# Moving the linear-attention branch into the edge stage of a graph, mixing and experts kernel

### What does this kernel compute?

```python
# graph branch, 4 heads of 64
h = xn @ W
e = leaky_relu(a_src[src] + a_dst[dst], 0.2)           # a loop edge for each node is added
alpha = exp(e - m[dst]) / sum over the target
gat = relu(layernorm(segment_sum(h[src] * alpha, dst) + bias + xn) * ln_gamma + ln_beta)
# mixing branch, 8 heads of 32
q, k, v = rmsnorm(xn) @ w_qkv;  q, k = elu(q) + 1, elu(k) + 1
kv = sum over nodes of k outer v;  z = 1 / (q . sum of k + 1e-6)
hh = xn + (q kv z) @ w_out + b_out
mix = hh + rmsnorm(hh) * w_norm2
x = x + gat + mix
# experts: top 2 of 8 by a router, gelu(xn2 @ W1[e] + b1[e]) @ W2[e] + b2[e]
x = x + weighted sum of the two experts on xn2 = layernorm(x)
```

### What does the change do?

Keys, values, queries and their sum leave `project`, which keeps the turned tiles in a new tensor `turned`, and leaves h plus the bias in the resident `sums`, which are no longer cleared; it loads and stores by chunks of seven tiles, and its loops are unrolled. The edge stage makes k, v and q of one tile every two pairs, from pair 4 on, and then the mixing branch (`attend`, `divide`, `turn_heads`, `project_out`) of one tile every 2 or 3 pairs, from pair 214 on. On each engine these steps stand ahead of the pair's own. Their buffers are single or double; `ps_tgt` goes from two buffers to one. Each node's own edge is weighed in place (`own_row`). Targets are loaded by group, 128 KB each, instead of six groups at once. The plan's tables go through DRAM and come back on 61 partitions. `combine` keeps three steps and `join` six, each on seven tiles but for the statistics, all on VectorE, with two ScalarE operations a tile in `join`; GpSimd has no work there.

```diff
+    s.big = sb("big", [P, TILES * ROW])
+    s.sums = s.big[:, :].rearrange("p (t d) -> p t d", d=ROW)
...
+def in_turn(steps, lag, count):
+
+    for n in range(count + max(lag)):
+        for k, step in enumerate(steps):
+            if 0 <= n - lag[k] < count:
+                step(n - lag[k])
+
...
+                def store(c):
+                    sp.wait_ge(rT_ready, (c + 1) * CHUNK)
+                    sp.dma_start(s.turned[c * P:(c + 1) * P, :], rT[:, c % 2, :, :].rearrange("p t d -> p (t d)")).then_inc(turned_stored[c % 2], 16)
+                    sp.wait_ge(h_ready, (c + 1) * CHUNK)
+                    sp.wait_ge(cols_ready, 2 * (c + 1) * CHUNK)
+                    sp.dma_start(s.node_rows[c * CHUNK * P:(c + 1) * CHUNK * P, :].rearrange("(t p) d -> p t d", p=P),
+                                 s.sums[:, c * CHUNK:(c + 1) * CHUNK, :]).then_inc(h_stored, 16)
...
+                for c in range(CHUNKS):
+                    if c + X_RING < CHUNKS:
+                        load(c + X_RING)
+                    store(c)
...
+                def evacuate(t):
+                    v.wait_ge(h_psum, t + 1)
+                    v.scalar_tensor_tensor(s.sums[:, t, 0:D], ps_h[:, t % 2, 0:D], h_scale[:, t:t + 1], bias_b[:, :],
+                                           ALU.mult, ALU.add).then_inc(h_ready, 1)
...
-                v.memset(s.kv[:, :, :], 0.0).then_inc(kv_parts, 1)
-                v.wait_ge(kv_parts, 1)
-                for j in range(4):
-                    a, b = MF * j, MF * (j + 1)
-                    v.tensor_copy(s.kv[a:b, :, a:b], acc[a:b, :, a:b]).then_inc(kv_parts, 1)
-                    v.tensor_copy(s.kv[a:b, :, P + j:P + j + 1], acc[a:b, :, P:P + 1]).then_inc(kv_parts, 1)
+                for t in range(CHUNK, 3 * CHUNK):
...
+                def normalise(t):
+                    act.wait_ge(scaled, 2 * (t // CHUNK + 1))
+                    if t >= R_RING:
+                        act.wait_ge(rT_psum, t - R_RING + 1)
+                    act.activation(r[:, t % R_RING, :], x_tile(t), ACT.Identity,
...
+                def project_h(t):
+                    if t == 0:
+                        pe.wait_ge(w_ready, 4 * C)
+                    pe.wait_ge(rT_ready, t + 1)
+                    if t >= 2:
+                        pe.wait_ge(h_ready, t - 1)
+                        pe.wait_ge(cols_ready, 2 * (t - 1))
+                    for c in range(C):
+                        mm = pe.matmul(ps_h[:, t % 2, 0:WIDE], rT[:, t // CHUNK % 2, t % CHUNK, c * P:(c + 1) * P], w_ext[:, c, :],
+                                       start=(c == 0), stop=(c == C - 1))
+                    mm.then_inc(h_psum, 1)
+
+                in_turn([transpose_r, project_h], [0, 2], TILES)
...
-                v.memset(s.big[:, :], 0.0).then_inc(shifted, 1)
...
+KV_FIRST = 4
+KV_AT = {KV_FIRST + 2 * t: t for t in range(TILES)}
+KV_END = KV_FIRST + 2 * TILES
+MIX_FIRST = KV_END + 14
+MIX_AT = {MIX_FIRST + t * (PAIRS - 12 - MIX_FIRST) // TILES: t for t in range(TILES)}
...
         reach_parts = sb("reach_parts", [P, TILES, PARTS, 2 * GH], BF16)
...
+        def in_pairs(steps, lag, at=()):
+            for n in range(PAIRS + max(lag)):
+                for table, late, step in at:
+                    if n - late in table:
+                        step(table[n - late])
+                for k, step in enumerate(steps):
+                    if 0 <= n - lag[k] < PAIRS:
+                        step(n - lag[k], (n - lag[k]) % PAIR_RING)
...
+                def fetch_targets(q):
+                    j = q % RING
+                    sp.dma_start(targets[:, j, :], s.dst_row[q * SPAN:(q + 1) * SPAN, :].rearrange("n o -> (n o)").partition_broadcast(P))\
+                      .then_inc(targets_in[j], 16)
...
+                def own_row(n, j):
+
+                    if n < TILES:
+                        own = s.sums[:, n, 0:D].rearrange("p (h f) -> p h f", h=GH)
+                        v.tensor_tensor(own, own, self_w[:, n, :].unsqueeze(2).to_broadcast([P, GH, GF]), ALU.mult).then_inc(self_set, 1)
+
...
+                def elu(t):
+                    u = t % 2
+                    v.wait_ge(expd, t + 1)
+                    if t >= 2:
+                        v.wait_ge(acc_done, t - 1)
+                        v.wait_ge(q_stored[u], 16 * (t // 2))
+                    v.scalar_tensor_tensor(keys[:, u, :], ps_kv[:, 0:D], 0.0, exps[:, 0:D], ALU.max, ALU.add).then_inc(keys_ready, 1)
+                    v.scalar_tensor_tensor(q_out[:, u, :], ps_q[:, 0:D], 0.0, exps[:, D:2 * D], ALU.max, ALU.add).then_inc(q_ready, 1)
...
+                in_pairs([own_row, one_hot, fold, add_sum, score, leaky, weigh, look_up], [0, 1, 2, 6, 2, 2, 3, 0],
+                         [(KV_AT, 2, elu), (KV_AT, 6, keep_kv), (MIX_AT, 2, divide), (MIX_AT, 6, measure)])
...
+                def exponents(t):
+                    u = t % 2
+                    act.wait_ge(kv_psum, t + 1)
+                    if t >= 1:
+                        act.wait_ge(q_ready, t)
+                    act.activation(exps[:, 0:D], ps_kv[:, 0:D], ACT.Relu, scale=-1.0).then_inc(bounded, 1)
+                    act.activation(exps[:, D:2 * D], ps_q[:, 0:D], ACT.Relu, scale=-1.0).then_inc(bounded, 1)
+                    act.wait_ge(ones_set, 1)
+                    if t >= 2:
+                        act.wait_ge(acc_done, t - 1)
+                    act.activation(values[:, u, :, 0:P], ps_kv[:, D:2 * D].rearrange("p (c n) -> p c n", c=C), ACT.Copy).then_inc(v_ready, 1)
+                    if t == TILES - 1:
+                        act.activation(values[:, u, :, P:P + 1], s.valid[:, t:t + 1].unsqueeze(2).to_broadcast([P, C, 1]), ACT.Copy).then_inc(v_ready, 1)
+                    act.wait_ge(bounded, 2 * t + 2)
+                    act.activation(exps, exps, ACT.Exp, scale=-1.0).then_inc(expd, 1)
...
+                def copy_headsT(t):
+                    act.wait_ge(headsT_psum, t + 1)
+                    if t >= 1:
+                        act.wait_ge(out_psum, t)
+                    act.activation(headsT, ps_turn, ACT.Copy).then_inc(headsT_ready, 1)
...
+                in_pairs([bound, copy_hot, weights, store_blank], [1, 0, 1, 0],
+                         [(KV_AT, -3, load_rT), (KV_AT, 1, exponents), (KV_AT, 3, store_q),
+                          (MIX_AT, -3, load_mix), (MIX_AT, 0, normalise), (MIX_AT, 2, store_xn), (MIX_AT, 3, copy_headsT),
+                          (MIX_AT, 5, copy_hh), (MIX_AT, 6, store_hh)])
...
+                def kv_and_q(t):
+                    u = t % 2
+                    pe.wait_ge(rT_in[u], 16 * (t // 2 + 1))
+                    if t >= 1:
+                        pe.wait_ge(keys_ready, t)
+                        pe.wait_ge(q_ready, t)
+                        pe.wait_ge(v_ready, t)
+                    for c in range(C):
+                        pe.matmul(ps_kv[:, :], rT[:, u, c * P:(c + 1) * P], s.wq[:, c, D:3 * D], start=(c == 0), stop=(c == C - 1))
+                    for m in range(C):
+                        for c in range(C):
+                            mm = pe.matmul(ps_q[:, m * P:(m + 1) * P], s.wq[:, c, m * P:(m + 1) * P], rT[:, u, c * P:(c + 1) * P],
+                                           start=(c == 0), stop=(c == C - 1))
+                    mm.then_inc(kv_psum, 1)
...
+                def accumulate(t):
+                    u = t % 2
+                    pe.wait_ge(keys_ready, t + 1)
+                    pe.wait_ge(v_ready, t + 1 + (t == TILES - 1))
+                    for m in range(C):
+                        mm = pe.matmul(acc[:, m, :], keys[:, u, m * P:(m + 1) * P], values[:, u, m, :],
+                                       start=False, stop=(t == TILES - 1), skip_group_check=True)
+                    mm.then_inc(acc_done, 1)
...
+                def project_out(t):
+                    u = t % 2
+                    if t == 0:
+                        pe.wait_ge(weights_in, 32)
+                    pe.wait_ge(xn_ready, t + 1)
+                    if t >= 1:
+                        pe.wait_ge(hh_ready, t)
+                    pe.matmul(ps_out, s.ident[:, :], xn[:, u, :], start=True, stop=False)
+                    pe.matmul(ps_out, s.ones[0:1, :], bout[0:1, :], start=False, stop=False)
+                    pe.wait_ge(headsT_ready, t + 1)
+                    for c in range(C):
+                        mm = pe.matmul(ps_out, headsT[:, c * P:(c + 1) * P], wo[:, c, :], start=False, stop=(c == C - 1))
+                    mm.then_inc(out_psum, 1)
+
+                pe.wait_ge(blank_set, 2)
+                pe.matmul(ps_acc[:, 0:D], s.ident[:, :], blank[:, 0, 0:D], start=True, stop=False, skip_group_check=True)
+                pe.matmul(ps_acc[:, D:C * (P + 1)], s.ident[:, :], blank[:, 0, D + 1:D + 1 + C], start=False, stop=False, skip_group_check=True)
+                in_pairs([turn_hot, target_scores, sum_pair], [0, 0, 3],
+                         [(KV_AT, 2, accumulate), (KV_AT, 0, kv_and_q),
```

(126 more changed lines are left out.)

975 lines of the change are left out of this document (446 added, 529 removed).

### Where does the old version spend its time?

The page is one execution under the profiler, slowest core; times in us unless marked ns, Lnnn a source line. Parts: engine busy times, 40 slices in busy tenths (PEclk is TensorE's granted clock), DMA queues, the critical chain, the costliest instruction groups (busy, mean ns, idle before and its releaser), DMA issues. The chain is left out here.

```text
span 5645.9 us, 79324 instructions
## 1 busy us (share of the span) xinstructions
PE 3160.7 (56%) x17248; PEld 2551.0 (45%) x17249; DVE 2758.2 (49%) x6993; ACT 1168.7 (21%) x3323; POOL 2541.6 (45%) x2690
## 2 busy tenths in 40 slices
PE   4997254545455555556565655540044300599998
PEld 3775133434344444444454444430023200599998
DVE  6554443434444444445454666678832400355554
ACT  2443011111111111111121111113322100133332
POOL 3000466666656666666665422224400066444444
PEclk9998676777777777777787755555555555799999
DMA  4111244444434434343433322233311143344443
GB/s 133 59 57 57 85 121 116 121 116 116 115 112 114 118 109 120 110 122 110 119 102 94 89 90 90 90 90 123 123 45 38 43 163 116 85 71 71 71 71 59
DMA packets 367615, 543.14 MB, mean 96 GB/s; under 512 B 65388, under 2 KB 299964, under 8 KB 367278
## 3 DMA queue, kind: packets, MB, share of 16 engines
q0 software_dynamic: 114496, 265.49, 19.3%
q1 hardware_dynamic: 205214, 227.03, 13.0%
q10 hardware_dynamic: 47728, 48.55, 2.5%
HBM read 396.24 MB, written 145.82 MB: 96 GB/s over the span
## 5 line engine op out<-in xcount | busy, mean ns | idle before, releaser
L1009 POOL DMA_INDIRECT rows<-node_rows,index x1564 | 1609.0, 1029 | 961.3 <-SPq L974 490.9
L1154 PE MATMUL ps_sum<-msg,hot 128*128 128x260 f32 x3904 | 1267.5, 480 | 1056.1 <-DVE big L1093 911.3
L1154 PEld LDWEIGHTS ps_sum<-msg,hot 128*128 128x128 f32 x3904 | 884.2, 238 | 1224.8 <-issue 1071.5
L1066 DVE TENSOR_REDUCE e<-ps_tgt 128x32 f32<-128x96 f32 x488 | 123.4, 253 | 1196.4 <-remote 1062.4
L1084 DVE TENSOR_TENSOR msg<-rows,msg 128x1024 f32<-128x1024 f32 x488 | 599.6, 1229 | 17.0 <-issue 2.7
L1102 ACT ACTIVATE hot<-ps_hot 128x512 f32<-128x512 bf16 x488 | 289.2, 593 | 1445.9 <-DMA found<-in_dst_dram,probe 1029.3
L1860 POOL DMA_INDIRECT out_dram<-big,x_rows x204 | 351.2, 1722 | 439.7 <-DVE big L1952 393.2
L1886 PEld LDWEIGHTS x_ps_hT<-x_rowsT,x_w_now 128*128 128x128 f32 x3264 | 397.9, 192 | 11.5 <-DVE x_w_now L1930 1.1
L1886 PE MATMUL x_ps_hT<-x_rowsT,x_w_now 128*128 128x128 f32 x3264 | 399.0, 276 | 0.7 <-DVE x_w_now L1930 0.7
L1895 PE MATMUL x_ps_out<-w,x_actT 128*128 x1632 | 386.0, 379 | 0.5 <-ACT x_actT L1911 0.5
L1925 DVE COPY x_rowsT<-x_ps_t 128x256 f32<-128x256 f32 x204 | 86.6, 424 | 584.8 <-PE x_ps_t L1876 583.7
(11 more groups left out here) (272 smaller groups left out, 4999.0 us busy)
## 6 DMA issues: line engine op xcount, KB each, us to landing
targets<-dst_row SPq DMA_DIRECT2D x66, 768.0 KB
expert_in<-c_blank ACTq DMA_DIRECT2D x51, 520.0 KB
x_rows<-expert_in SPq DMA_DIRECT2D x204, 130.0 KB
rows<-node_rows,index POOLq DMA_INDIRECT x1564
node_rows<-h_out SPq DMA_DIRECT2D x98, 132.0 KB
h_row<-node_rows SPq DMA_DIRECT2D x98, 132.0 KB
queries<-q_out SPq DMA_DIRECT2D x98, 128.0 KB, 1.7
q_in<-queries SPq DMA_DIRECT2D x98, 128.0 KB
```

Of the source, the lines that this page charges most:

```text
L1009: g.indirect_dma_start(rows[:, j, k, :], None, s.node_rows, bass.IndirectOffsetOnAxis(ap=index[:, b, j * G + k:j * G + k + 1], axis=0)).th ...
L1066: v.tensor_reduce(e1[:, j % 2, :, :], ps_tgt[:, j % 2, 0:G * PARTS * 2 * GH].rearrange("p (g q k) -> p g k q", g=G, q=PARTS), AX.X, ALU.ad ...
L1154: mm = pe.matmul(ps_sum[:, j % 2, 0:SUM], hot[:, j % MSGS, k * P:(k + 1) * P], msg[:, j % MSGS, k, :], start=(k == 0), stop=(k == G - 1))
```

### How long did it take before?

| what | value |
|---|---|
| time, median | 5652.81 us |
| profiled execution | 5647.6 us, span 5645.9 us |
| PE / DVE / ACT / POOL busy | 3160.7 / 2758.2 / 1168.7 / 2541.6 us |
| granted TensorE clock, mean | 0.737 of full |
| moved by DMA | 543.14 MB, 96 GB/s |
| clearing `big` before the edge stage | 21.3 us |

### Did it help?

Run time went down by 14.4%.

The changed kernel takes 4839.1 us (median of 8 runs, 4823.8 to 4856.3) against 5655.4 us (median of 8 runs of the kernel before, taken with it): ratio 0.8555, 95% interval 0.8534 to 0.8576. That is 816 us less, and 79 us more than the 4,760 us of the forecast. The profiled execution has a span of 4850.5 us against 5645.9 us.

What follows compares the result with a forecast made beforehand. It took gathers (about 2,080 us) and TensorE as near limits while edges are handled, TensorE as bounding the projection. Sum: 5,653 - 320 - 45 - 460 - 115 + 50 = 4,763; predicted 4,760 us, between 4,500 and 5,040 us.

Steps and rivals of the forecast that it cites:

- Projection, -320 us forecast: In the projection, bound by TensorE's 26 matmuls a tile: 1.7 us a tile stays, 210 us for 530, 320 less.
- Between the stages, -45 us forecast: Between stages, without the clearing of the sums (21 us), the wait for targets and a reduction: 45 us less.
- Combine, -460 us forecast: In combine, three VectorE steps, 1,792 elements at 1.2 ns each, take 110 us for 570: 460 us less.
- Join, -115 us forecast: In join, 14 us a chunk makes 200 us for 315: 115 us less.
- The edge stage, +50 us forecast: In the edge stage, 750 us of mixing beside 1,425 us fits under 2,550 us; fixed order costs 50 us more.
- Targets by group: In the edge stage, finer loads of targets smooth the arrivals; no size of its own.
- The way to slower: In the edge stage, mixing steps ahead of pairs' own add 1,010 us in series: 5,720 us; slower has chance 0.03.

### Why was the prediction right, and which term missed?

- **The outcome.** A gain was forecast, 4,760 us with a range of 4,500 to 5,040 us, and the kernel takes 4839.1 us, ratio 0.8555 (0.8534 to 0.8576). The main cause of the gain: the linear-attention branch left two stages that ran before and after the edges, projection and combine, and these shrank from 530 to 164 us and from 588 to 97 us, 857 us together; the same branch costs only 264 us inside the edge stage, measured by leaving it out there (ratio 0.8089 against 0.8555). Join, which got no work of the branch taken away, gives 136 us more by its new form. With 42 us between the stages and about 40 us of the edge stage without the branch (below), that accounts for 811 of the 816 us.
- **What of the 857 us is the move.** Both stages also got chunks of seven tiles, and the move was not run without them. In the projection TensorE was busy for 458 of 530 us and had 20 of its 26 matmuls a tile taken away, so a better form of the old work could have gained 72 us at most. In combine nearly all of TensorE's 337 us belonged to the branch, but only 167 of VectorE's 406 us; the graph branch's 247 us (five groups of operations of 256 elements) became 89 us there and 39 us in the edge stage. How the 491 us of combine divide between the move and this new form is open.
- **Luck in the number.** The forecast lies 79 us off. The edge stage alone was missed by 191 us, and three terms that gained 46, 31 and 21 us more than forecast took half of that back.
- **Projection, -320 us forecast, -366 us measured.** The step was that TensorE bounds it with 26 matmuls a tile, and that 1.7 us a tile would stay. The bound was right: TensorE was busy for the whole of an 80 us window before. The size was too cautious: 1.7 us was taken where the trace shows a period of 1.14 us a tile at the stage's end, in which ScalarE goes through four operations a tile without a gap, and 164 us for the stage with its filling.
- **Between the stages, -45 us forecast, -42 us measured.** The clearing of the sums (21.3 us), a wait for targets and one reduction are gone.
- **Combine, -460 us forecast, -491 us measured.** VectorE bounds the new stage, as forecast, busy 93 of 97 us. Two long steps a chunk were priced at 1.2 ns an element; they take 2,004 and 2,009 ns for 1,792 elements, 1.12 ns each, and the seven statistics 402 ns each where 430 ns were taken. The old stage was also 18 us longer than the 570 us it was read as. The Trainium skill, in "VectorE: DVE Perf Modes" (the section on the TRN2 errata), gives (N + 151)/0.96 ns for an fp32 addition of two tensors; an estimate by it is 2,024 ns for 1,792 elements and 424 ns for 256. The traces agree: 2,009 to 2,017 ns and 425 to 428 ns. One long operation takes 2,009 ns where seven short ones take 7 x 425 = 2,975 ns.
- **Join, -115 us forecast, -136 us measured.** That its new form makes it is shown by a kernel with the old join alone: 132 us more. Chunks, an idle GpSimd and unrolled loops came together there. Part of the gain was not in the forecast: beside GpSimd a VectorE addition took 828 ns, without it 428 ns. The trace of the old join shows how: of its VectorE operations with two inputs in SBUF, 193 start while a GpSimd operation runs, and they end 0.28 us after that one's end (the median, for each of the four steps), whenever they started; the same steps take 425 ns when they start alone, and the statistics, with one input, take 427 ns either way. Combine before had the same: of two such steps, 192 operations start beside GpSimd and end 0.28 us after it, with medians of 589 and 741 ns. The Trainium skill, in "SBUF — State Buffer" (section "SBUF: two separate sides"), says that a VectorE operation with two SBUF inputs and a GpSimd one that reads SBUF exclude each other: the one that starts first keeps the shared pair of ports for its whole instruction, and the other waits. The traces agree.
- **The edge stage, +50 us forecast, +241 us measured: the step that failed.** It added 750 us of TensorE work to 1,425 us, found 2,180 us under the 2,550 us of the stage, and took nearly all of the work as hidden. The work was sized right (the eight groups of mixing matmuls take 725 us together), and at the higher granted clock (0.74 to 0.85) the sums of the pairs took 453 ns in place of 480. But on one chip, with and without the mixing, TensorE's busy time differs by 519 us (1,952 against 1,433), its idle time by only 266 us (801 against 1,067), and the stage by 253 us. (Busy time counts overlapping matmuls once, so it grew by less than 725 us.) Half of the added busy time went into the waits, where nearly all of it was forecast to go. A likely reason, argued and only in part tested, is the fixed order of steps: an engine that waits at one step can't run a mixing step that stands behind it.
- **What the price consists of.** No single part makes it. Relative to the changed kernel, each edit alone: mixing steps behind the pair's own, -38 us; 228 us less of TensorE's busy time, -49 us; no exponentials on ScalarE, -18 us; none of the branch's transfers, -15 us; a seventh slot in the ring, +7 us (nothing). Only the first two are clear of the intervals. How the parts combine to 264 us stays open; VectorE's own 166 us of mixing work (1,362 against 1,195 us) was not taken away alone.
- **Where the price lies.** The phase of keys and queries looks dear, 6.5 us a pair (153 pairs in 1,000 us) against 5.3 us (246 pairs in 1,300 us) in the phase of attention and output. But its pairs are the longer ones without any mixing too: 5.7 us against 4.8 us, and 5.8 us against 4.9 us in the kernel before. They take more gathers, 549 for those 153 pairs (3.6 a pair) against 721 for the 246 (2.9 a pair). With and without the mixing on one chip, the first phase costs 135 us for its 200 pairs and the second 108 us for 262, so the price is spread over both.
- **Targets by group.** The forecast let finer loads smooth the arrivals. Without the mixing the stage lasts 2,527 us with seven slots for gathered rows, on a chip where the kernel before took 5,653 us, against 2,567 us before; with six slots, on a chip that is 1% quicker, 2,502 us. That is about 40 us at most, and the finer loads weren't run alone.
- **The way to slower** was that each tile's mixing steps add their old 1,010 us in series; that sum also holds the six matmuls a tile that stay in the projection. The branch adds 264 us, about a quarter of it.

This window of the timeline after (start, length, engine, line) shows how one tile's keys and queries lengthen a pair:

```profile
1004.61 1.88 PE L1391 MATMUL ps_kv<-wq,area 128*128 128x512 f32 x4
...
1006.33 1.05 PE L1394 MATMUL ps_q<-area,wq 128*128 128x128 f32 x8
...
1007.55 2.00 PE L1379 MATMUL ps_sum<-msg,hot 128*128 128x260 f32 x8
...
1009.04 0.65 ACT L1289 ACTIVATE area<-area 128x512 f32<-128x512 f32 x1
...
1009.72 0.42 DVE L1211 SCALAR_TENSOR_TENSOR area<-ps_kv,area 128x256 f32<-128x256 f32 x1 [4.59 <-ACT area L1289]
...
1010.39 0.34 DVE L1162 TENSOR_SCALAR hotT<-targets,pair_node_id 128x512 bf16 x1
1010.65 0.25 DVE L1168 TENSOR_REDUCE e<-ps_tgt 128x32 f32<-128x96 f32 x1
1010.79 0.23 PEld L1360 LDWEIGHTS ps_hot<-ident_h,hotT 128*128 128x128 bf16 x4 [1.65 <-issue]
```

Keys and queries of one tile hold TensorE from 1004.6 to 1007.4 us, then the pair's sum follows, ScalarE finishes the exponentials at 1009.7 us, and only then does VectorE make the next pair's one-hot (1010.4 us). TensorE stands still from 1009.6 us until that is done at 1010.7 us. Leaving out the exponentials alone brought 18 us, within the intervals, so this chain is not the main cause; that other waits take its place when it goes is a likely reason, not shown.

### What carries over to other kernels?

Work moved from a stage that one engine bounds into a stage where that engine idles nearly half the time can be a large gain, but price what comes back by a fraction, not near zero: here a branch with 725 us of matmuls and 166 us of VectorE work cost 264 us. Before moving steps, ask what ends the idle time they are to fill, and whether a fixed order lets them run in it. Before calling one phase of a stage dear, look at what the same phase takes without the work. For elementwise stages, a few long VectorE operations over several tiles, with GpSimd left idle, beat a tile-by-tile chain over three engines, here by 132 us for 98 tiles: an operation of 1,792 elements takes 2,009 ns, seven of 256 take 2,975 ns, and beside GpSimd one of them took 828 ns.

### What did the runs show of the hardware?

- A GpSimd tensor operation beside VectorE made a VectorE addition of two SBUF tensors take 828 ns in place of 428 ns (256 elements on 128 partitions, fp32). In the combine stage before and in the old join, a VectorE operation with two SBUF inputs that starts while such a GpSimd operation runs ends 0.28 us after the end of that one, in the median of each step (385 operations). The statistics, with one input, take 427 ns beside GpSimd and without it.
- TensorE's granted clock was higher in the kernels that gave it more to do, which gives part of the price back: in the edge stage it was 0.76 without the mixing, 0.81 with 228 us less of TensorE's busy time than in the changed kernel and 0.85 in that, means over stretches at the two levels of 1.2 and 2.4 GHz, and one matmul of a pair's sum took 472, 461 and 453 ns in the mean. So taking work off the engine lengthened the matmuls that stayed, here by 8 ns each, and that is a part of why 228 us less of busy time saved only 49 us.
- GpSimd spends 0.95 us on one gather of 128 rows and 0.30 us of issue ahead of the next, so it starts one every 1.25 us when nothing holds it; 1,564 of them would be 1,955 us. With the measured mean of 1,047 ns and its issue it takes 2,106 us of a stage of 2,808 us, and 2,089 us of 2,502 us without the mixing, so it is not the only bound there either, and one more slot in its ring changed nothing.
